# Tiled products of each group in one run, masks behind them, and the q and k tiles in the pairs of banks

## The chip, the cores and the metric

The kernel runs on one core of one Trainium2 chip. The metric is the device time of one execution in microseconds; three runs of the kernel before gave 271.86, 273.83 and 273.94 us, a median of 273.83. The engines are named as in the profile: PE is TensorE (PEld its weight loads), DVE VectorE, ACT ScalarE, POOL GpSimd, SP SyncE.

## The reference

Two transformer layers on x of 4 x 256 tokens x 256 channels, with 16 heads of 16 channels in each. Layer 0 is adaptive-norm attention with 4 shared key heads, rotary positions and a sparse mask. Layer 1 is attention with normalized queries and keys and an additive mask (all zero in these inputs), followed by an MLP of 1024 hidden channels.

```python
# layer 0
h = (x - mu) * rsqrt(var + eps) * (1 + scale) + shift
q, k, v = heads(h @ Wq.T), heads(h @ Wkd.T @ Wku.T), heads(h @ Wkd.T @ Wvu.T)
scores = where(mask, -inf, rope(q) @ rope(k).T / 4)      # 256 x 256 for each head
x = x + (softmax(scores) @ v) @ Wo.T
# layer 1
q, k, v = split((ln(x) * (scale1 + 1) + shift1) @ Wqkv.T + bias)
scores = (q / |q| * sm) @ (k / |k|).T + attn_bias
x = x + ((softmax(scores) @ v) @ Wproj.T + bproj) * gamma1
x = x + (gelu((ln(x) * (scale2 + 1) + shift2) @ Wfc1.T + bfc1) @ Wfc2.T + bfc2) * gamma2
```

## The kernel before

**Units and groups.** The attention of one batch element in one layer is a unit k: units 0 to 3 are layer 0, 4 to 7 layer 1. The 16 heads of a unit are handled in four groups g of four heads. All engines run their own written order of the same units; semaphores join them. In the text n is k + 1, nn is k + 2 and p is k - 1: a unit carries, between its own groups, the preparation of the next two units and the end of the one before.

**Two sets of scores.** A softmax needs the maximum of each query row, and the kernel needs the probabilities with the keys on the partitions. So it computes the scores twice. `scores(k, g)` (L1031) has queries on the partitions; DVE takes its row maxima in `maxima` (L720) and writes their negatives beside the queries in `stack`. `shifted_queries(k, g)` (L1047) transposes queries and maxima into the bank OB, ACT copies them to `q2` (`take_shifted`, L499), and `scores_T(k, g)` (L1059) then gives the scores less their maxima with keys on the partitions. ACT takes their exponential (`exps`, L503), two heads at a time. `outputs(k, g)` (L1081) multiplies by the values, and a column of ones gives the sum. ACT copies the result (`take_outputs`, L510), PE transposes it back (`transposed_outputs`, L1098), and DVE divides (`divide`, L729). The scores of a group are computed two groups ahead of its `scores_T`.

**Tiles of the array.** `scores` and `scores_T` contract over 32 rows for each of four heads (row tiles, 32x128 in the profile); `outputs` gives 32 columns for each of four heads (column tiles, 128x32). Everything else on PE uses the whole array: transposes, projections, the fills (`fill`, L1003, which transposes `stack` into the q and k tiles), and in layer 0 the masks. A mask is a product of an identity with the mask's values; in layer 0 it opens the accumulation of `scores` (`open_scores`, L1018) and of `scores_T`, and the products of the heads are added to it. In layer 1 the masks are left out by a branch ahead of unit 3, when the mask given is zero.

**Banks.** PSUM has eight banks of 512 columns. Six are three pairs, which `pair_order` (L73) gives out in turn: two uses by `scores_T`, two by `scores`, one by `project_outputs` in each unit, and a few others. A use waits until the use three places before it was taken (`take_pair`, L913; `pair_consumed`, L904): an `st` pair by its exponential, an `s` pair by its maxima. Bank OB holds the outputs and, in its second half, the shifted queries, so `shifted_queries(k, g)` also waits for the division two groups back. Bank XB serves norm, projection, fill and gathered outputs in turn (`xb_order`, L48), each waiting for ACT's copy of the one before.

**Order on PE in one unit.** In `unit` at L1128: `scores_T(k, 0)`, transposes of the outputs, `scores(k, 2)`, shifted queries, gathered outputs of unit p, `outputs(k, 0)`; then `scores_T(k, 1)`, transposes, `project_outputs(p)`, the transposed norm, shifted queries, `scores(k, 3)`, `outputs(k, 1)`, `fill(n, 0)`; and so on. So between the shifted transposes of a group and the `scores_T` that needs their copy lie, as a rule, a `scores` and an `outputs`. ACT (`unit`, L518) takes both exponentials of a group one behind the other and the outputs at the group's end. On DVE (`unit`, L788) the two `maxima` of a group stand together and the division of the group behind them; in layer 1 `prepare` and the head norms (L699 to L712) work on unit nn.

**Prologue.** DVE does `maxima(0, 0)`, `prepare(1, 1)`, `norm_stats(2)` and then `maxima(0, 1)` (L857 to L865); PE opens the masks of `scores(0, 0)` early (L1228).

## Time and profile before

| | before |
|---|---|
| median of 3 runs | 273.83 us (271.86 to 273.94) |
| profiled execution | 274.07 us, span 271.8 us |
| mean granted TensorE clock | 0.979 |
| busy: PE, PEld | 254.2 us (94%), 176.3 us (65%) |
| busy: DVE, ACT, POOL | 184.8 (68%), 142.8 (53%), 79.4 us (29%) |
| chain that ended last, by engine | PE 78%, DVE 12%, issue 3%, DMA 2%, ACT 2% |
| `maxima` L725 | 128 instructions, 67.5 us |
| `exps` L507 | 64 instructions, 55.3 us |
| `scores_T` L1076, `outputs` L1094 | 512 products each, 34.1 and 31.5 us |

The span is the time from the first to the last instruction of the core. Busy time is the time in which an engine had an instruction in it; products on PE overlap, since each starts before the last has drained, so the distance between the starts of two operations tells more than their durations. The chain is followed back from the last instruction: at each step to what released it, or to the instruction before it on its engine. The units of the loop lie between about 25 and 220 us; behind them comes the MLP, whose products fill PE.

### The profile page before, as it was taken

Reading aid. Unit: us, or ns where it says so; the run is one execution under the profiler, and the core shown is the slowest. Engines: PE = TensorE matmul, PEld = TensorE weight load, DVE = VectorE, ACT = ScalarE, POOL = GpSimd, SP = SyncE. Lnnn points to the kernel's source line nnn. Section 1 sums busy time; section 2 is a strip of 40 time slices with the busy share of each in tenths; the row PEclk is TensorE's granted clock in tenths of the full one; section 3 lists DMA queues with packets and bytes.
Section 4 is the critical chain, followed back from the end, with each engine's and each line's share of the span. In section 5 each row is a group of like instructions: output and inputs, shape, how many; then the busy total and the mean of one; then the engine's idle time right before and its main releaser. Section 6 shows DMA issues by size and latency. Waiting matters only on the chain.

```text
span 271.8 us, 6171 instructions
## 1 busy us (share of the span) xinstructions
PE 254.2 (94%) x2453; PEld 176.3 (65%) x2453; DVE 184.8 (68%) x511; ACT 142.8 (53%) x260; POOL 79.4 (29%) x130
## 2 busy tenths in 40 slices
PE   7986799989998999999999999999879899999995
PEld 2644356657655755775675566566546588999995
DVE  2488225777696534676787889789965747977482
ACT  2241345545554454556777677777777475234150
POOL 3324801093779332303233330432200110200000
PEclk9998599999999999999999999999999999999999
DMA  6993007004100000000000000000000000101011
GB/s 195 349 331 92 0 11 301 4 0 121 40 0 2 1 2 2 0 2 0 2 0 2 1 2 0 4 0 2 2 0 4 0 2 0 40 1 41 0 39 46
DMA packets 8205, 11.16 MB, mean 41 GB/s; under 512 B 1512, under 2 KB 7024, under 8 KB 8048
## 3 DMA queue, kind: packets, MB, share of 16 engines
q1 hardware_dynamic: 7472, 10.67, 12.0%
q8 instruction: 22, 0.36, 0.5%
q10 hardware_dynamic: 704, 0.08, 0.2%
q14 instruction: 7, 0.06, 0.1%
HBM read 9.69 MB, written 1.06 MB: 40 GB/s over the span
## 4 chain that ended last, share of the span: by engine, by line
PE 78%; DVE 12%; issue 3%; DMA 2%; ACT 2%; SPq 1%; POOL 1%; DVEq 0%
PE ps L993 10%; PE ps L1076 10%; PE ps L1094 9%; PE ps L1214 9%; PE ps L1200 7%; PE ps L1042 6%; PE ps L999 5%; PE ps L1124 5%; DVE stack L725 4%; PE ps L1066 4%; PE ps L1101 4%; PE ps L1055 3%; PE ps L1024 3%; DMA vaug<-in_hide_k_d 2%; PE ps L969 2%
## 5 line engine op out<-in xcount | busy, mean ns | idle before, releaser
L725 DVE TENSOR_REDUCE stack<-ps 128x2 f32<-128x324 f32 (+1 forms) x128 | 67.5, 586 | 33.6 <-PE ps L1042 33.5
L507 ACT ACTIVATE prob<-ps 128x768 f32<-128x768 f32 (+1 forms) x64 | 55.3, 915 | 32.4 <-PE ps L1076 32.4
L1076 PE MATMUL ps<-q,qk 32*128 32x256 f32 (+1 forms) x512 | 34.1, 381 | 0.1
L1094 PE MATMUL ps<-prob,vaug 128*32 128x256 f32 (+1 forms) x512 | 31.5, 364 | 1.5 <-issue 0.5
L1076 PEld LDWEIGHTS ps<-q,qk 32*128 32x128 f32 x512 | 23.8, 189 | 11.1 <-issue 10.1
L341 POOL TENSOR_SCALAR var_eps<-mv 128x2 f32<-128x2 f32 x12 | 2.7, 222 | 95.0 <-DVE mv L661 95.0
L564 ACT ACTIVATE prob<-ps,bfc_sb 128x256 f32<-128x256 f32 x32 | 14.6, 478 | 23.9 <-PE ps L1200 23.6
L993 PE MATMUL ps<-wqkv_sb,hT 128*128 128x512 f32 (+1 forms) x64 | 23.0, 492 | 0.0
L1094 PEld LDWEIGHTS ps<-prob,vaug 128*32 128x32 f32 x512 | 14.0, 110 | 13.0 <-issue 6.0
L501 ACT ACTIVATE q<-ps 128x256 f32<-128x256 f32 x32 | 12.2, 383 | 17.0 <-PE ps L1055 16.8
L512 ACT ACTIVATE oT_raw<-ps 128x256 f32<-128x256 f32 x32 | 12.3, 384 | 13.1 <-PE ps L1094 13.1
L1200 PE MATMUL ps<-h_hi,w_lo 128*128 128x256 f32 x64 | 18.7, 293 | 0.0
L1214 PE MATMUL ps<-w_hi,g_lo 128*128 128x256 f32 x64 | 18.5, 288 | 0.0
L1214 PE MATMUL ps<-w_hi,g_hi 128*128 128x256 f32 x64 | 18.1, 283 | 0.0
L1214 PE MATMUL ps<-w_lo,g_hi 128*128 128x256 f32 x64 | 18.1, 283 | 0.0
L732 DVE RECIPROCAL den<-ps 128x8 f32<-128x8 f32 x32 | 6.5, 204 | 17.0 <-PE ps L1101 16.7
L1200 PE MATMUL ps<-h_hi,w_hi 128*128 128x256 f32 x64 | 18.1, 283 | 0.0
L1200 PE MATMUL ps<-h_lo,w_hi 128*128 128x256 f32 x64 | 18.1, 283 | 0.0
L999 PE MATMUL ps<-ident,stack 128*128 128x128 f32 x104 | 17.4, 287 | 0.4 <-DVE stack L691 0.2
L1066 PE MATMUL ps<-hide,ident_b 128*128 128x384 bf16 x64 | 14.1, 346 | 2.5 <-DVE stack L725 2.5
L999 PEld LDWEIGHTS ps<-ident,stack 128*128 128x128 f32 x104 | 10.9, 141 | 7.5 <-issue 3.2
L1055 PE MATMUL ps<-ident,stack 128*128 128x128 f32 x64 | 13.1, 286 | 2.7 <-DVE o L737 2.7
(123 smaller groups left out, 507.2 us busy)
## 6 DMA issues: line engine op xcount, KB each, us to landing
w_ada_sb<-in_w_ada1T SPq DMA_DIRECT2D x1, 1536.0 KB, 9.0
w_ada_sb<-in_wfc1T SPq DMA_DIRECT2D x1, 1024.0 KB, 5.3
gamma<-gamma_dram SPq DMA_DIRECT2D x1, 1024.0 KB, 6.9
w_ada_sb<-in_wfc2T SPq DMA_DIRECT2D x1, 1024.0 KB, 5.6
wqkv_sb<-in_wqkvT SPq DMA_DIRECT2D x2, 384.0 KB, 9.2
out<-xs SPq DMA_DIRECT2D x3, 256.0 KB, 2.1
xs<-in_x SPq DMA_DIRECT2D x2, 256.0 KB, 3.6
w_ada_sb<-in_w_adaT SPq DMA_DIRECT2D x1, 512.0 KB, 4.1
```

The costliest lines, as they stand in the source:

```text
L507: nc.scalar.activation(prob[:, g % 2, 2 * a:2 * a + 2, 0:cols], ps[:, bank:bank + 2, 0:cols], ACT.Exp, scale=scale).then_inc(exp_done, 1)
L564: nc.scalar.activation(gT[:, f, :], ps[:, bank, col:col + T], ACT.Gelu_apprx_tanh, bias=bfc1_sb[:, f:f + 1]).then_inc(gelu_done, 1)
L725: nc.vector.tensor_reduce(stack[:, k % 2, :, GROUP * g + 2 * a + j, D], ps[:, bank_of(*use) + j, 0:cols].rearrange("p (t k) -> p t k", t=N ...
L993: last = mm(ps[:, bank, col:col + n1 - n0], hT[:, c, t * P:(t + 1) * P], w[:, c, n0:n1], start=c == 0, stop=c == NC - 1)
L999: last = tr(ps[:, bank, at * T + t * P:at * T + (t + 1) * P], stack[:, n % 2, t, first:first + GROUP, :].rearrange("p h s -> p (h s)"), id ...
L1042: last = mm(ps[:, bank, col:col + k1 - k0], queries[slot(j), t * P:(t + 1) * P], keys_of[slot(j), k0:k1], start=not opened, stop=not opene ...
L1055: last = tr(ps[:, OB, T + t * P:T + (t + 1) * P], stack[:, k % 2, t, GROUP * g:GROUP * (g + 1), :].rearrange("p h s -> p (h s)"), ident[:])
L1066: mm(ps[:, bank, 0:3 * P], ident_b[:], hide[:, 1, :], start=True, stop=False)
L1076: last = mm(ps[:, bank, col:col + T - q0], qk[slot(j), key_at(k, g), kt * P:(kt + 1) * P], q2[slot(j), g % 2, q0:T], start=not opened, sto ...
L1094: last = mm(ps[slot(j), OB, q0:T], vaug[L][:, k % 2, kt, j if L == 0 else GROUP * g + j, :], prob[:, g % 2, j, kt * T:kt * T + T - q0], st ...
L1200: last = mm(ps[:, bank, col:col + T], w[:, c, f * P:(f + 1) * P], h[:, i % 2, c, :], start=c == 0 and w is w1_lo, stop=c == NC - 1 and h i ...
L1214: last = mm(ps[:, FC2_BANK + t, 0:C], g[:, f, t * P:(t + 1) * P], w[:, f, :], start=f == 0 and g is g_lo, stop=f == NF - 1 and w is w2_lo)
```

## The change

On PE the products in row and column tiles of a group stand together: `tiled` calls `scores_T(k, g)`, the `outputs` of the group before, and `scores` two groups ahead. Whole-array work follows in one run. The mask of `scores` no longer opens the accumulation but closes it (`mask_scores`); that of `scores_T` still opens it. `outputs`, and with it `take_outputs`, `transposed_outputs` and `divide`, come one group later than before. `gathered_outputs(p)` moves from group 0 to group 1, just ahead of `project_outputs(p)`.

The fills of all units but the first leave XB for the pairs of banks, with semaphores of their own. On ACT the copy of the outputs stands between a group's two exponentials. On DVE a division stands between a group's two `maxima`; `residual`, `norm_stats` and `norm_apply` move by some places, and in the prologue `maxima(0, 1)` comes ahead of `norm_stats(2)`. `norm_stats` writes its waiting memsets to a tile of its own.

```diff
@@ pair_order, xb_order
         for g in range(NG):
             order += [("st", k, g, a) for a in range(2)]
+            u = k + (g + 2) // NG
+            if u < UNITS:
+                order += [("s", u, (g + 2) % NG, a) for a in range(2)]
+            if g == 0 and layer(k) == 1:
+                order.append(("fill", k, 3))
             if g == 1:
                 order.append(("projected", p) if p >= 0 else ("ada1",))
+            if g > 0 and n < UNITS:
+                order.append(("fill", n, g - 1))
...
@@ ACT
             def unit(k):
                 n, nn, p = k + 1, k + 2, k - 1
                 exps(k, 0, 0)
+                if p >= 0:
+                    take_outputs(p, 3)
                 exps(k, 0, 1)
                 if n < UNITS and layer(n) == 1:
                     take_qkv(n, 2)
                 take_shifted(k, 1)
+                if layer(k) == 1:
+                    take_fill(k, 3)
+
+                exps(k, 1, 0)
+                take_outputs(k, 0)
+                exps(k, 1, 1)
                 if p >= 0:
                     take_gathered(p)
-                take_outputs(k, 0)
-                if layer(k) == 1:
-                    take_fill(k, 3)
-
-                exps(k, 1, 0)
-                exps(k, 1, 1)
+                if n < UNITS:
+                    take_fill(n, 0)
                 take_shifted(k, 2)
                 take_norm(nn)
...
@@ DVE
             def unit(k):
                 n, nn, p = k + 1, k + 2, k - 1
                 maxima(k, 2, 0)
+                if p >= 0:
+                    divide(p, 3)
                 maxima(k, 2, 1)
                 if n < UNITS and layer(n) == 1:
                     head_norms_newton()
                     head_norms_scale()
+                    norm_stack(n, 0)
+                    norm_stack(n, 1)
+
+                maxima(k, 3, 0)
                 divide(k, 0)
...
@@ PE
+            def mask_scores(k, g, masked):
+
+                banks = [bank_of("s", k, g, j // 2) + j % 2 for j in range(GROUP)]
+                if layer(k) == 0:
+                    for j, bank in enumerate(banks):
+                        last = mm(ps[:, bank, 0:NT * SPAN], ident_b[:], hide[:, 0, 0:NT * SPAN], start=False, stop=True)
+                        if j % 2 == 1:
+                            last.then_inc(pair_written, 1)
...
+            def tiled(k, g, masked):
+
+                scores_T(k, g, masked)
+                if g > 0:
+                    outputs(k, g - 1)
+                elif k > 0:
+                    outputs(k - 1, 3)
+                u, h = k + (g + 2) // NG, (g + 2) % NG
+                if u < UNITS:
+                    scores(u, h, masked)
+                    mask_scores(u, h, masked)
+
             def unit(k, masked):
                 n, nn, p = k + 1, k + 2, k - 1
-                scores_T(k, 0, masked)
+                tiled(k, 0, masked)
                 if p >= 0:
                     transposed_outputs(p, 3)
                 if n < UNITS and layer(n) == 1:
                     project_qkv(n, 2)
-                scores(k, 2, masked)
                 shifted_queries(k, 1)
+                if layer(k) == 1:
+                    fill(k, 3)
+
+                tiled(k, 1, masked)
                 if p >= 0:
                     gathered_outputs(p)
-                outputs(k, 0)
-                if layer(k) == 1:
-                    fill(k, 3)
-
-                scores_T(k, 1, masked)
                 transposed_outputs(k, 0)
                 if p >= 0:
                     project_outputs(p)
                 else:
                     setup_layer1()
-                transposed_norm(nn)
-                shifted_queries(k, 2)
-                scores(k, 3, masked)
-                outputs(k, 1)
                 if n < UNITS:
                     fill(n, 0)
-
+                shifted_queries(k, 2)
+                transposed_norm(nn)
+
+                tiled(k, 2, masked)
                 transposed_outputs(k, 1)
-                scores_T(k, 2, masked)
                 if nn < UNITS:
                     project_qkv(nn, 0)
+                elif n == UNITS:
+                    fc1(0, range(0, 2))
                 shifted_queries(k, 3)
                 if n < UNITS:
-                    scores(n, 0, masked)
                     fill(n, 1)
-                else:
-                    fc1(0, range(0, 2))
-                outputs(k, 2)
-
-                scores_T(k, 3, masked)
+
+                tiled(k, 3, masked)
...
```

## Rows read from the trace of the kernel before

**Rows 1.** Stretches: bounds, length, then busy us of each engine, PE clock, DMA share, GB/s
```profile
25.00:35.20 10.20, 8.69 (x66) 4.43 (x67) 2.96 (x7) 2.28 (x4) 8.04 (x14) 0.50 0.00 0
156.00:179.40 23.40, 23.30 (x232) 14.32 (x227) 19.96 (x51) 17.39 (x30) 7.07 (x9) 1.00 0.01 2
179.40:201.20 21.80, 19.97 (x220) 12.87 (x216) 19.70 (x52) 16.21 (x28) 4.71 (x5) 1.00 0.01 2
201.20:219.80 18.60, 16.41 (x180) 11.31 (x176) 11.14 (x29) 12.46 (x20) 2.22 (x3) 1.00 0.00 1
```
**Rows 2.** Timeline of PE, unit 5: start us, us, engine, line, operation
```profile
155.28 1.15 PE L1076 MATMUL ps<-q,qk 32*128 32x256 f32 x16
156.35 0.44 PE L1101 MATMUL ps<-ident,oT_raw 128*128 128x128 f32 x2
...
158.45 0.51 PE L1042 MATMUL ps<-qr 32*128 32x256 f32 x8
158.89 0.44 PE L1055 MATMUL ps<-ident,stack 128*128 128x128 f32 x2
...
161.45 1.15 PE L1076 MATMUL ps<-q,qk 32*128 32x256 f32 x16
...
167.76 1.15 PE L1076 MATMUL ps<-q,qk 32*128 32x256 f32 x16
...
170.66 0.38 PE L1055 MATMUL ps<-ident,stack 128*128 128x128 f32 x2
170.97 0.51 PE L1042 MATMUL ps<-qr 32*128 32x256 f32 x8
...
172.09 1.07 PE L1094 MATMUL ps<-prob,vaug 128*32 128x256 f32 x16
173.10 1.15 PE L1076 MATMUL ps<-q,qk 32*128 32x256 f32 x16
...
178.60 1.15 PE L1076 MATMUL ps<-q,qk 32*128 32x256 f32 x16
```
**Rows 3.** Timeline of ACT in unit 5
```profile
162.62 1.94 ACT L507 ACTIVATE prob<-ps 128x1024 f32<-128x1024 f32 x2 [0.20 <-PE ps L1076]
...
170.86 0.60 ACT L482 ACTIVATE raw<-ps 128x512 f32<-128x512 f32 x1
171.35 0.38 ACT L501 ACTIVATE q<-ps 128x256 f32<-128x256 f32 x1
172.20 0.60 ACT L490 ACTIVATE qr<-ps 128x512 fp32r<-128x512 f32 x1 [0.47 <-PE ps L999]
...
173.23 0.39 ACT L512 ACTIVATE oT_raw<-ps 128x256 f32<-128x256 f32 x1 [0.16 <-PE ps L1094]
```
**Rows 4.** Timeline of DVE from group 3 of unit 5 into unit 6
```profile
177.09 2.49 DVE L725 TENSOR_REDUCE stack<-ps 128x2 f32<-128x512 f32 x4 [0.92 <-PE ps L1042]
179.49 0.68 DVE L696 TENSOR_REDUCE ss<-raw_a 128x32 f32<-128x512 f32 x1
...
180.68 0.18 DVE L701 TENSOR_SCALAR ss<-ss 128x64 f32<-128x64 f32 x1
...
181.90 0.23 DVE L706 SCALAR_TENSOR_TENSOR nt_a<-rs 128x64 f32<-128x64 f32 x1
```
**Rows 5.** Timeline of POOL in group 3 of unit 5
```profile
177.04 0.72 POOL L361 TENSOR_TENSOR raw<-raw,qv_bias_sb 128x256 f32<-128x256 f32 x1 [3.57 <-ACT raw L482]
177.85 1.04 POOL L363 TENSOR_TENSOR raw_a<-raw 128x512 f32<-128x512 f32 x1
```
**Rows 6.** Timeline of PE in unit 2, layer 0
```profile
99.54 0.82 PE L1066 MATMUL ps<-hide,ident_b 128*128 128x384 bf16 x4
100.29 0.94 PE L1076 MATMUL ps<-q,qk 32*128 32x256 f32 x16
```
**Rows 7.** Timeline of PE at the start of unit 0
```profile
24.68 1.17 PE L1066 MATMUL ps<-hide,ident_b 128*128 128x384 bf16 x4 [2.08 <-DVE stack L725]
...
34.92 1.06 PE L1076 MATMUL ps<-q,qk 32*128 32x256 f32 x16
```

More of the change, by code:

```diff
@@ L85, in pair_order @@
                 order.append(("count",))
-            u = k + (g + 2) // NG
-            if u < UNITS:
-                order += [("s", u, (g + 2) % NG, a) for a in range(2)]
             if (k, g) == (UNITS - 1, 2):
@@ L91, in pair_order @@
     return order + [("projected", UNITS - 1)]
+ACT_USES = ("st", "fill", "fc1")
 XI = {use: n for n, use in enumerate(xb_order())}
@@ L98 @@
 PI = {use: n for n, use in enumerate(PAIR_USES)}
-DI = {use: n for n, use in enumerate(use for use in PAIR_USES if use[0] not in ("st", "fc1"))}
+DI = {use: n for n, use in enumerate(use for use in PAIR_USES if use[0] not in ACT_USES)}
+FI = {use: n for n, use in enumerate(use for use in PAIR_USES if use[0] == "fill")}
 def bank_of(*use):
@@ L276, in wait_taken @@
                 engine.wait_ge(ob_taken, OI[use] + 1)
+            elif use in FI:
+                engine.wait_ge(fill_taken, FI[use] + 1)
             else:
@@ L794, in unit @@
                     head_norms_scale()
-                divide(k, 0)
-                if k == 1:
-                    count_biased(0)
-                if n < UNITS and layer(n) == 1:
                     norm_stack(n, 0)
                     norm_stack(n, 1)
+                maxima(k, 3, 0)
+                divide(k, 0)
+                maxima(k, 3, 1)
                 if p >= 0:
@@ L804, in unit @@
                     take_ada1()
-                maxima(k, 3, 0)
-                maxima(k, 3, 1)
+                if k == 1:
+                    count_biased(0)
+                norm_stats(k + 3)
+                if n < UNITS:
+                    maxima(n, 0, 0)
                 divide(k, 1)
+                if n < UNITS:
+                    maxima(n, 0, 1)
                 if k == 1:
@@ L812, in unit @@
                     split_h(k - (UNITS - 2))
-                norm_stats(k + 3)
+                norm_apply(k + 3)
+                prepare(nn, 0)
                 if n < UNITS:
-                    maxima(n, 0, 0)
-                norm_apply(k + 3)
+                    maxima(n, 1, 0)
+                divide(k, 2)
                 if n < UNITS:
-                    maxima(n, 0, 1)
-                divide(k, 2)
-                prepare(nn, 0)
+                    maxima(n, 1, 1)
                 if k == 0:
@@ L859, in _ @@
             prepare(1, 1)
+            for a in range(2):
+                maxima(0, 1, a)
             dve.wait_ge(x_rest_in, 16)
@@ L863, in _ @@
             nc.vector.tensor_scalar(sm_l[:], scale_sb[:], 4.605170185988092, None, ALU.min).then_inc(sm_min, 1)
-            for a in range(2):
-                maxima(0, 1, a)
             norm_apply(2)
@@ L904, in pair_consumed @@
             def pair_consumed(use):
-                if use[0] == "fc1":
+                if use[0] == "fill":
+                    pe.wait_ge(fill_taken, FI[use] + 1)
+                elif use[0] == "fc1":
                     pe.wait_ge(gelu_done, EARLY)
@@ L1171, in unit @@
                     project_qkv(nn, 1)
+                if n < UNITS:
+                    shifted_queries(n, 0)
+                    fill(n, 2)
+                else:
+                    fc1(0, range(2, 4))
                 if k == 0:
@@ L1175, in unit @@
                     count_biased()
-                if n < UNITS:
-                    shifted_queries(n, 0)
-                    scores(n, 1, masked)
-                    fill(n, 2)
-                    outputs(k, 3)
-                else:
-                    fc1(0, range(2, 4))
             def fc1(i, hidden):
```

97 lines of the change are left out of this document (43 added, 54 removed).

## The prediction, made before the changed kernel was run

> **What bounds the kernel now.** I read the chain of work that ended last, then busy time by unit of the loop, then one unit engine by engine. The chain lies mostly on PE. In a unit of the second layer PE is busy 23.30 of 23.40 us, DVE 19.96 and ACT 17.39 [rows 1]: PE is full, but DVE has only some 15% to spare. Between 25.0 and 35.2 us the granted clock is 0.50, which is 1.2 GHz; in the later units it is 1.00, or 2.4 GHz [rows 1]. Ahead of that stretch PE was idle for 2.08 us, waiting for `maxima` on DVE [rows 7].
>
> **What a switch costs.** In one uniform run a round of four tile products of 256 columns takes 0.216 us, as a whole-array product of that size does: eight of them, two transposes of 0.11 and 0.15 of leaving and entering fill the 2.10 us from 156.35 to 158.45 [rows 2]. Four rounds of `scores_T` would be 0.86, yet the next operation starts 1.07 later (155.28 to 156.35): 0.21 is switching, in the first round and behind the last. `outputs` takes 1.01 (172.09 to 173.10), so 0.14. `scores` of layer 1 takes 0.44 (158.45 to 158.89), two rounds of half that stream, so about 0.22. Entering from whole-array work costs 0.09 more (two transposes take 0.31 and not 0.22, 170.66 to 170.97), and the first transpose behind a tiled run about 0.06. An excursion out of whole-array work and back is 0.15 plus its own 0.21, 0.14 or 0.22. The direct neighbours at 172.09 and 173.10, column tiles and then row tiles, pay the inner shares alone.
>
> **Edit 1, the run of tiled products.** Three excursions per group are 1.02 us, less 0.15 for each direct neighbour; one excursion with three members is 0.15 + 0.57 = 0.72. A unit of layer 1 has three direct neighbours already and saves 4 x 0.30 - 0.45 = 0.75; one of layer 0 has one and saves 1.05. Over eight units this is 7 us, if nothing waits.
>
> **Edit 2, the order around it, layer 1.** One group laid out, its zero at the start of `scores_T`. `scores_T` ends at 1.07, `outputs(g-1)` at 2.07. The first `exps` starts 1.17 after `scores_T` (161.45 [rows 2], 162.62 [rows 3]) and takes 1.02, so it ends at 2.20. The second tile of `scores` stands three pair uses behind the first of `scores_T` and waits for it: 2.25 in place of 2.07. `scores` ends at 2.69. On ACT `take_outputs` now stands between the two `exps`; it begins 1.14 after `outputs` (172.09, 173.23), at 2.21, and the second exponential runs 2.49 to 3.52.
> *Groups 2 and 3.* Two transposes 0.27, projection 1.72, two shifted transposes 0.22, four of `fill` 0.44, entry 0.09: PE could open the next `scores_T` at 5.44. But that needs the copy of the shifted queries, on ACT behind the copy of the projection. The latter starts 0.20 after the shifted transposes begin (170.66, 170.86), the former 0.49 later and takes 0.38 [rows 3]. With the shifted transposes at 4.69 it ends at 5.76. Before, `scores` and `outputs` stood in between and hid it. DVE is as late: `fill` is now a pair use, so the next `scores_T` needs both maxima tiles of this group taken, where it needed one. They start at 2.82; four reduces take 2.49 and the division in their midst 0.51 [rows 4], to 5.8. Either way the group takes 5.85, and it took 5.34 and 5.50 [rows 2].
> *Group 1.* `project_outputs` stands two transposes behind `gathered_outputs`, whose copy waits for the second exponential: ACT is free at 3.42, a 512-column copy of 0.60 ends at 4.02, and PE, at 3.40, waits 0.66. Projection 1.73, `fill` 0.44: 6.24. ACT copies the fill in two parts (0.60 [rows 3], and a smaller one), begun at 6.4 and 6.9, and only then the shifted queries, 7.2 to 7.6, while PE has 0.66 of transposes and an entry to do: another 0.65. The group takes 7.64, and took 6.31.
> *Group 0.* Behind group 3 DVE owes `prepare` and the head norms. The projection's copy ends at 5.5 there, bias and squares on POOL take 1.9 (0.72, 1.04 and gaps [rows 5]), DVE's sum 0.68 and eight small dependent steps 2.0 (five take 1.22, 180.68 to 181.90 [rows 4]): 10.2, which is 4.35 in the next group. From there two reduces 1.2, then the division 0.5, which now comes behind them, and only then the shifted transposes (6.1); the second pair of reduces ends at 7.3. The group takes 7.4, and took 6.17.
> Such a unit: 7.4 + 7.64 + 5.85 + 5.85 = 26.7 against 23.3, **+3.4**, for units 4 and 5. Unit 6 has no projection to lie over the DVE chain, so its groups 2 and 3 stay at 5.85: 26.7 against 21.8 [rows 1], **+4.9**. Unit 7 laid out alike (5.85, 6.65, 5.2, and 3.7 to its last `outputs`) gives 21.4 against 18.6, **+2.8**.
>
> **Layer 0.** `scores_T` 0.87 (0.94 to its modelled end), masks 0.75 with entry [rows 6], `outputs` about 0.8, half of its second key tile being absent. The masks ahead of `scores_T` don't need the shifted copy, so they lie over it. What stays: 0.18 for the exponential and 0.6 for the gathered copy per unit and more; in group 0 of units 1 and 2 the shifted transposes wait 1.1 for the division behind the maxima, where part of such a wait was there before; ahead of unit 3 the load of the flag has nothing queued in front, 0.6. Group by group units 0 to 3 then take 98.6 against 97 up to unit 4: **+1.6**, taken between -3 and +5.
>
> **Edit 3, the prologue.** `maxima(0, 1)` now comes ahead of `norm_stats(2)` (about 1.0 on DVE), and masks follow their scores. I get the first masks of `scores_T` at 24.0 in place of 24.68, with PE idle 0.8 in place of 2.08. Whether the clock still falls no row says. In unit 7 PE idled 2.2 of 18.6 us in pieces, and the clock stayed 1.00 [rows 1]. I take that it stays. Then: masks to 24.75, `scores_T` to 25.6, its first exponential to 26.5, `scores` and masks 1.27 to 27.86, shifted 0.22, a wait for maxima to 28.8, masks to 29.5: the second `scores_T` begins there and not at 34.92 [rows 7], **-5.4**. At 1.2 GHz it would be about -1.3.
> The new semaphores and `wait_stats` cost nothing: the waits were there, and the memsets lie in DVE's step waits.
>
> **A rule of the skill.** Rows 2 show each change between tilings as 0.1 to 0.2 us. The Trainium skill (TensorEngine Tiling (Array Packing), Key Properties) says that changing the tiling mode drains the engine. By that alone fewer changes are pure gain, which is rival A. Rows 1 show DVE and ACT at 20.0 and 17.4 of 23.4 us behind PE. The same page of the Trainium skill (Performance Considerations, PSUM Bottleneck) says that tiling speeds up TensorE but not the evacuation of PSUM, which can become the bottleneck. By this rule the change gives its saving back.
>
> **Sum** on the profiled execution of 274.07 (a span of 271.8 and 2.3 around it): -5.4 + 1.6 + 3.4 + 3.4 + 4.9 + 2.8 = +10.7. That execution lies 0.24 above the median of 273.83, so the forecast is 284.6.
>
> **Rivals.** (A) *PE's switches alone count; faster.* 274.1 - 7 - 5.4 = 261.7. For it: PE is 99% busy in units 4 and 5, and a direct change is seen to be cheaper. Against it: four operations now stand right behind the copy that they need. It decides below 1.6 us of new waits per unit (12.4 over 8); I count over 4 in layer 1. (B) *DVE is not late.* The chain into group 0 and the bare divisions of units 6 and 7 vanish, 1.5 x 3 + 1.2 x 3 = 8: 276.5. For it: small steps could run in gaps ahead of the maxima. Against it: DVE's 20 us per unit. (C) *The clock falls anyway* between 25 and 35 us, 4.1 more: 288.6. For it: PE still waits about 1.0 for the first exponential and 0.7 for maxima there. (D) *A direct change costs what two do*, 7 more: 291.5. Against it: 172.09 to 173.10.
>
> **How the numbers follow.** Forecast 0.57, A 0.11, B 0.13, C 0.16, D 0.03. The range 276 to 290 takes the forecast, C and the larger part of B. A measurement of this kernel can tell about 1% from no change; 271.1 to 276.6 is such a time. To it go 0.07 of B, which lies on that bound, and 0.01 of A: same 0.08, faster 0.10, slower 0.82.
>
> **What would show it.** Right: `outputs` and `scores` follow `scores_T` with no entry between; in layer 1 groups 2 and 3 take 5.8 to 5.9, group 1 about 7.6, group 0 about 7.4; PE idles ahead of `project_outputs` for the gathered copy, and ahead of `scores_T` for the shifted copy or for DVE; the clock is 1.0 at 25 to 35 us. Wrong: units of layer 1 at 23.3 or less (A), group 0 near 5.9 (B), a clock of 0.50 near 30 us (C), direct changes of more than 0.25 (D).

## The result and the profile after

The changed kernel takes 293.02 us (median of four executions, 291.88 to 297.90) beside 273.88 for the one before on the same chip (median of four, 271.86 to 279.15). Some executions of either kernel run longer at a lower clock, and without these the ratio is 1.0673, 95% interval 1.0613 to 1.0733. It is slower, as forecast, but by 19 us and not by 11, and it lies outside the range of 276 to 290. The profiled execution is the one of 293.56 us, with a span of 291.6.

The profile's page: busy time by engine, and the chain that ended last, by engine.
```profile
PE 250.2 (86%) x2453; PEld 177.9 (61%) x2453; DVE 189.6 (65%) x511; ACT 140.8 (48%) x260; POOL 78.7 (27%) x130
...
PE 56%; DVE 17%; ACT 15%; issue 4%; POOL 2%; DMA 2%; SPq 1%; DVEq 0%
```
PE is busy 4 us less than before (254.2), part of it because the prologue now runs at the higher clock, and it holds only 56% of the chain. Stretches of the changed kernel, columns as in [rows 1]; the last three are units 5, 6 and 7 up to the last `outputs`:
```profile
25.00:35.20 10.20, 8.32 (x115) 5.16 (x115) 5.43 (x18) 3.89 (x7) 8.58 (x16) 1.00 0.00 0
159.86:187.00 27.14, 23.02 (x224) 14.54 (x225) 21.76 (x50) 17.02 (x31) 7.03 (x10) 1.00 0.01 2
187.00:213.99 26.99, 20.14 (x217) 13.35 (x217) 20.93 (x51) 16.03 (x29) 6.12 (x7) 0.99 0.01 1
213.99:237.55 23.56, 19.42 (x203) 13.15 (x203) 10.82 (x28) 14.66 (x23) 2.19 (x3) 0.94 0.00 1
```
The clock is 1.00 where it was 0.50. Unit 5 takes 27.1 us where it took 23.3, and PE is idle for 4.1 of them. Timeline of PE in unit 5:
```profile
159.86 1.15 PE L1090 MATMUL ps<-q,qk 32*128 32x256 f32 x16 [0.32 <-DVE stack L729]
160.93 1.07 PE L1108 MATMUL ps<-prob,vaug 128*32 128x256 f32 x16
162.20 0.51 PE L1040 MATMUL ps<-qr 32*128 32x256 f32 x8 [0.19 <-ACT prob L510]
162.63 0.44 PE L1115 MATMUL ps<-ident,oT_raw 128*128 128x128 f32 x2
162.91 1.89 PE L999 MATMUL ps<-wqkv_sb,hT 128*128 128x256 f32 x8
166.00 0.41 PE L1069 MATMUL ps<-ident,stack 128*128 128x128 f32 x2 [1.20 <-DVE o L741]
...
167.15 1.15 PE L1090 MATMUL ps<-q,qk 32*128 32x256 f32 x16 [0.31 <-DVE stack L729]
...
171.27 1.99 PE L1138 MATMUL ps<-wproj_sb,w_ada_sb 128*128 128x256 f32 x8 [0.47 <-ACT w_ada_sb L519]
...
175.03 1.15 PE L1090 MATMUL ps<-q,qk 32*128 32x256 f32 x16 [0.68 <-ACT q L504]
...
181.02 1.15 PE L1090 MATMUL ps<-q,qk 32*128 32x256 f32 x16 [0.39 <-ACT q L504]
```
`outputs` now follows `scores_T` without an entry between, and every group has its wait: for the division, for the gathered copy, for the shifted copy, and in each run of tiled products for the exponential. Over the whole kernel these are among the largest (waits: us in total, times, longest):
```profile
PEld ps L1069 <- DVE stack L729: 18.9, 15, 2.7
PE ps L1069 <- DVE o L741: 12.2, 9, 2.1
PE ps L1040 <- ACT prob L510: 6.8, 29, 1.1
PEld ps L1138 <- ACT w_ada_sb L519: 5.5, 8, 0.7
```

The time from one `scores_T` to the next, from the timelines (the last of unit 7 runs on into the closing stage and is left out):
```
            before: groups 0 to 3        after: groups 0 to 3
unit 0      9.14 7.23 5.96 6.24          5.06 6.88 6.20 6.89
unit 1      5.97 7.26 5.96 6.23          5.64 8.21 6.20 8.98
unit 2      6.85 7.26 6.39 6.78          5.65 8.21 6.59 6.74
unit 3      6.73 7.26 5.72 5.17          6.41 8.21 6.28 5.57
unit 4      6.17 6.31 5.33 5.51          7.30 7.88 5.99 5.99
unit 5      6.17 6.31 5.34 5.51          7.29 7.88 5.99 5.99
unit 6      6.17 6.31 4.58 4.82          7.29 7.88 5.91 5.90
unit 7      5.28 6.31 4.45               6.91 6.90 5.31
```

### The profile page after: what moved, and what is told of

It reads as the page before. It is cut to its first block, busy times and chain, and to the rows that moved or that the text cites. A ratio compares the mean times of both kernels' runs of the same rounds, so it can differ in the third digit from the quotient of the medians.

```text
span 291.6 us, 6167 instructions
## 1 busy us (share of the span) xinstructions
PE 250.2 (86%) x2453; PEld 177.9 (61%) x2453; DVE 189.6 (65%) x511; ACT 140.8 (48%) x260; POOL 78.7 (27%) x130
## 4 chain that ended last, share of the span: by engine, by line
PE 56%; DVE 17%; ACT 15%; issue 4%; POOL 2%; DMA 2%; SPq 1%; DVEq 0%
ACT prob L510 10%; PE ps L1090 10%; DVE stack L729 9%; PE ps L1232 8%; PE ps L1218 8%; PE ps L999 6%; PE ps L1040 6%; PE ps L1138 5%; PE ps L1080 3%; PE ps L1050 3%; PE ps L1005 2%; DMA vaug<-in_hide_k_d 2%; PE ps L1115 1%; ACT w_ada_sb L519 1%; PE ps L1069 1%
## 5 line engine op out<-in xcount | busy, mean ns | idle before, releaser
L729 DVE TENSOR_REDUCE stack<-ps 128x2 f32<-128x324 f32 (+1 forms) x128 | 69.4, 586 | 47.7 <-PE ps L1050 28.1
L510 ACT ACTIVATE prob<-ps 128x768 f32<-128x768 f32 (+1 forms) x64 | 58.4, 915 | 24.8 <-PE ps L1090 24.7
L1090 PEld LDWEIGHTS ps<-q,qk 32*128 32x128 f32 x512 | 24.5, 188 | 15.0 <-DVE stack L729 5.8
L1069 PE MATMUL ps<-ident,stack 128*128 128x128 f32 x64 | 12.6, 279 | 12.2 <-DVE o L741 12.2
L480 ACT ACTIVATE raw<-ps 128x384 f32<-128x384 f32 (+1 forms) x16 | 8.7, 544 | 27.5 <-PE ps L999 27.5
L1069 PEld LDWEIGHTS ps<-ident,stack 128*128 128x128 f32 x64 | 7.4, 140 | 21.5 <-DVE stack L729 18.9
L1005 PE MATMUL ps<-ident,stack 128*128 128x128 f32 x104 | 16.4, 277 | 0.8 <-ACT qk L499 0.7
L1040 PE MATMUL ps<-qk 32*128 32x162 f32 x256 | 13.3, 320 | 3.7 <-ACT prob L510 3.7
L673 DVE TENSOR_SCALAR xn<-xs,mv,rstd 128x256 f32<-128x256 f32 x24 | 13.6, 607 | 3.6 <-POOL rstd L342 3.6
```

The source lines that it names most:

```text
L510: nc.scalar.activation(prob[:, g % 2, 2 * a:2 * a + 2, 0:cols], ps[:, bank:bank + 2, 0:cols], ACT.Exp, scale=scale).then_inc(exp_done, 1)
L729: nc.vector.tensor_reduce(stack[:, k % 2, :, GROUP * g + 2 * a + j, D], ps[:, bank_of(*use) + j, 0:cols].rearrange("p (t k) -> p t k", t=N ...
L1005: last = tr(ps[:, bank, at * T + t * P:at * T + (t + 1) * P], stack[:, n % 2, t, first:first + GROUP, :].rearrange("p h s -> p (h s)"), id ...
L1040: last = mm(ps[:, bank, col:col + k1 - k0], queries[slot(j), t * P:(t + 1) * P], keys_of[slot(j), k0:k1], start=t == 0, stop=t == NT - 1 a ...
L1069: last = tr(ps[:, OB, T + t * P:T + (t + 1) * P], stack[:, k % 2, t, GROUP * g:GROUP * (g + 1), :].rearrange("p h s -> p (h s)"), ident[:])
L1090: last = mm(ps[:, bank, col:col + T - q0], qk[slot(j), key_at(k, g), kt * P:(kt + 1) * P], q2[slot(j), g % 2, q0:T], start=not opened, sto ...
```

## The experiments

Groups are named as in this table, and "group 0" without more is that of units 4 and 5. The chips of the experiments ran the kernel before in 275.5 to 276.4 us (medians), so ratios are compared: the changed kernel stands at 1.067. In the diffs "..." leaves out what stays.

**e1: the prologue's order alone.**
```
-            norm_stats(2) ... sm_l ...
-            for a in range(2):
-                maxima(0, 1, a)
+            for a in range(2):
+                maxima(0, 1, a)
+            norm_stats(2) ... sm_l ...
```


> The kernel before, with one edit: in DVE's prologue the four reductions of maxima(0, 1) stand ahead of norm_stats(2) and the clamp of the scale, as in the changed kernel. Masks stay ahead of their scores, no tiled run. Theory (the prologue's gain is DVE's order, and it pays because PE's idle ahead of the first masks of scores_T shrinks and the clock stays at 2.4 GHz over 25 to 35 us): the second scores_T starts at 30 us in place of 34.92, and the kernel takes 269 us. Rival 1 (the clock falls anyway, or it stays only with masks behind their scores): 272.5 to 273. Rival 2 (the later norm_apply(2) hurts unit 0): 274 or more.

Measured: 272.66 us, ratio 0.9842 (0.9789 to 0.9896). The same stretch as before, and the PE operation that followed an idle time of 2.08 us in [rows 7]:
```profile
25.00:35.20 10.20, 8.53 (x104) 5.06 (x105) 5.36 (x18) 3.90 (x7) 7.90 (x14) 1.00 0.00 0
```
```profile
25.06 0.81 PE L1066 MATMUL ps<-hide,ident_b 128*128 128x384 bf16 x4 [1.07 <-DVE stack L725]
```
The idle time fell by half, the clock stayed at 2.4 GHz in this stretch, and group 0 of unit 0 took 5.88 in place of 9.14. So DVE's order is what brings the gain. The whole executions agree: the mean granted clock was 0.982 to 1.000 in the six of e1 and 0.970 to 0.991 in the eleven of the kernel before beside them. The second `scores_T` began at 31.68 and not at the expected 30, since `outputs(0, 0)` still stands in that group. With h1 below this is the fastest kernel of the study: one reordering of DVE that takes the gain in the prologue and none of the change's costs.

**h1: the whole prologue on the kernel before.** `scores(0, 0)` and `scores(0, 1)` with their masks behind them and the wider first key tile, beside the edit of e1:
```
-            banks = open_scores(0, 1, True) ... fill(0, 2) ... scores(0, 1, True, banks)
+            fill(0, 2) ... scores_then_masks(0, 1)
```


> The kernel before with the whole prologue of the changed one: the reductions of maxima(0, 1) ahead of norm_stats(2) as in run e1, and in the prologue the masks of the scores behind the scores themselves, which then include the first SPAN keys of tile 0. Theory (the gain is the clock that DVE's order keeps; the masks' place adds what PE waits less at the start): the first scores_T starts 0.5 to 0.9 us earlier than in e1 (25.8), the rest of unit 0 alike, 268.5 to 269.5 on a chip where before takes 274, ratio 0.980. Rival (the masks filled PE's waits for the fills; behind them they lengthen its path): 0.2 to 0.8 us slower than e1, ratio 0.987.

Measured: ratio 0.9893 (0.9857 to 0.9930). The first `scores_T` began at 26.32 and not before 25.80, and the clock fell in this stretch for 3.4 us:
```profile
25.00:35.20 10.20, 8.01 (x84) 4.48 (x88) 5.00 (x18) 3.23 (x7) 7.38 (x14) 0.83 0.01 2
```
The theory falls: the gain is DVE's order, and the place of the masks adds nothing to it. Whether it costs anything the two overlapping intervals leave open. PE's idle time ahead of the first masks of `scores_T` was 0.68 here, shorter than in e1, and the clock fell all the same, if for less long than the 10.2 us of the kernel before. So a shorter idle time ahead of these masks goes with the end of the long fall, but it alone does not keep the clock up.

**e2: the shifted copy first on ACT.**
```
-                if nn < UNITS:
-                    take_qkv(nn, 0)
                 take_shifted(k, 3)
+                if nn < UNITS:
+                    take_qkv(nn, 0)
```
and alike in the other groups; in group 1 PE also runs `shifted_queries` ahead of `fill`.


> The changed kernel, with one edit: ACT copies the shifted queries ahead of the projection (take_qkv) or the fill that stands beside it, in every group, and in group 1 PE runs shifted_queries ahead of fill. Theory (forecast's step: in groups 2 and 3 of layer 1 DVE is as late as the copy, in group 1 only the copy of the fill stands in front): group 1 of units 4 and 5 loses 0.5 of its 7.88 us, groups 2 and 3 stay at 5.9 to 6.0, layer 0 loses 0.3 per group at most; 289 us. Rival 1 (ACT's order alone holds groups 2 and 3): these fall to 5.5, and the kernel takes 285. Rival 2 (DVE's division holds the shifted transposes anyway): no change, 292 to 293.

Measured: ratio 1.0767 (1.0702 to 1.0831). Groups 2 and 3 stayed at 5.90 and 6.03, as the forecast's "either way" has it, and group 1 fell to 7.65. But group 0 rose to 7.89, which no theory had: the projection's copy came later, POOL's squares behind it, and the head norms and the division behind those. This also shows the chain into group 0, by making it longer.

**e3 and g0: the head norms out of the way of the division.** e3 moves `head_squares(n, 1)` and all of the norms behind `maxima(k, 2, 1)` of the next unit; g0 moves two newton steps alone:
```
 unit(k), at its end:   head_norms_start()
-                       head_norms_newton()
-                       head_norms_newton()
 unit(k), behind maxima(k, 2, 1):
+                    head_norms_newton()
+                    head_norms_newton()
                     head_norms_newton()
```


> The changed kernel, with one edit: for units of layer 1 DVE runs head_squares(n, 1) and the whole chain of the head norms in the next unit, behind maxima(k, 2, 1), in place of at the end of the unit ahead of maxima(k, 2, 0) and divide(p, 3). Theory (in group 0 the division waits behind the head norms, which wait for POOL's squares): group 0 of units 4, 5 and 6 falls from 7.3 to about 6.1 us, the other groups stay, 289.5 us. Rival (the chain is only moved: norm_stack is then late for fill(n, 0) in group 1, or the reductions of group 0 pay): group 1 grows by what group 0 loses, 292 to 294.

> The changed kernel, with one edit: head_squares and the start of the head norms stay at the end of DVE's unit, the two head_norms_newton there move behind maxima(k, 2, 1) of the next unit, where the third one stands. Run e3, which moved the squares too, took group 0 to 6.0 us and group 1 to 9.65. Theory (only what DVE does after the squares arrive and before the division counts; POOL's wait is hidden): group 0 of units 3 to 6 falls to 6.2 us, group 1 grows by at most 0.5 as the stack and the maxima behind it come later: 290.5. Rival (any DVE work taken out of the one group comes back in the next): group 1 takes 9 and more, 293 to 295.

Measured: e3 1.0854 (1.0789 to 1.0918), groups 6.00 and 9.65; g0 1.0821 (1.0746 to 1.0897), groups 6.00 and 9.15. Group 0 fell as its theory said, so the norms ahead of the division are what held it; group 1 took everything back, as the rivals said. The sum of groups 0 and 1 was 15.17 in the changed kernel, and 15.65 and 15.15 here. Part of what the whole times grew by is the clock: between the prologue and the closing stage it was at 0.50 for 13.6 us in e3's profile and for 10.2 in g0's, against 3.4 in the changed kernel's.

**e4: the gathered transposes at the end of group 0.**
```
                     fill(k, 3)
+                if p >= 0:
+                    gathered_outputs(p)
                 tiled(k, 1, masked)
-                if p >= 0:
-                    gathered_outputs(p)
```
and `take_gathered(p)` on ACT ahead of `exps(k, 1, 0)`.


> The changed kernel, with one edit: gathered_outputs(p) stands at the end of group 0, behind fill(k, 3), and its copy on ACT ahead of exps(k, 1, 0), in place of group 1 behind the tiled run and the second exponential. Theory (PE waits ahead of project_outputs because the copy stands behind the second exponential): that wait of 0.7 goes and the copies behind it come earlier; group 1 of units 4 and 5 falls from 7.88 to about 6.8 us, of which 0.44 goes over to group 0 as the transposes, unless PE waited there; 288 us. Rival (the copy ahead of the first exponential delays it, or the transposes wait for division (p, 3) in group 0): 292 to 294.

Measured: ratio 1.0652 (1.0600 to 1.0704). Group 1 went to 7.39 and group 0 to 7.36, a gain of 0.4 per unit, not the 1.1 less 0.44 expected. In the whole time it can't be seen.

**f1, f2, f5: DVE's reductions made short.** In layer 1 only 64 of 256 columns are reduced, which leaves work out:
```
-            ps[:, bank_of(*use) + j, 0:cols].rearrange(...)
+            ps[:, bank_of(*use) + j, 0:cols].rearrange(...)[:, :, 0:(SPAN, 64)[layer(k)]]
```
f1 does this to the changed kernel, f2 to the one before, f5 to e2.


> The changed kernel, but for units of layer 1 DVE's maxima reduce only the first 64 of each 256 columns (a maximum over a part of the keys: this leaves computation out), so that a reduction takes some 0.2 us in place of 0.6. Every wait stays. Theory (in the changed kernel DVE is late, as a chain of reductions, division and head norms that begins only behind the tiled run): group 0 of units 4 to 6 falls from 7.3 to below 6.5 us, and the sum of a unit of layer 1 from 27.2 to 25 or less; groups 2 and 3 fall only to some 5.7, since the copy of the shifted queries on ACT is as late there. 284 us. Rival (PE's waits for ACT alone bind, and DVE's time is hidden behind them): units stay at 27, 291 us or more.

> The kernel before with the same short reductions in layer 1. Theory (PE is full there and DVE is not waited for): units 4 and 5 stay at 23.3 us, 274 us, within 1% of the kernel before. Rival (DVE is waited for there as well, in part): 22.9 or less per unit, 271.

> The changed kernel with the short reductions of layer 1 and with ACT's copy of the shifted queries ahead of the copies of projection and fill, as in the run e2. Theory (groups 2 and 3 are held by DVE and ACT at once, each of which alone gives little back): groups 2 and 3 of layer 1 fall to 5.5 us, which is PE's own work and its waits for the exponential, units 4 and 5 to 24.5, the kernel to 282. Rival (something else holds them, the waits for the exponentials): they stay above 5.8.

Measured: f1 1.0429 (1.0312 to 1.0545), groups 6.32, 7.88, 5.99, 5.99 and 4.92, 4.93 for the last two of unit 6; f2 1.0044 (1.0000 to 1.0088), units 4 and 5 at 23.33 as before; f5 1.0430 (1.0337 to 1.0524), groups 7.09, 7.14, 5.89, 5.72. Taking 6.4 us of reductions from a unit of layer 1 changes nothing in units 4 and 5 of the kernel before and some 7 us in the whole of the changed one (the difference of the ratios of f1 and of the change): DVE became a bound only by the new order. It holds group 0, and groups 2 and 3 of unit 6. In units 4 and 5 groups 2 and 3 have a second holder, ACT: neither f1 nor e2 frees them, and both together gain 0.3 in group 3. The forecast of 5.5 for f5 missed, and its rows tell why. Timeline of PE, then of ACT, f5:
```profile
184.99 0.38 PE L1070 MATMUL ps<-ident,stack 128*128 128x128 f32 x2
...
185.21 0.60 PE L1006 MATMUL ps<-ident,stack 128*128 128x128 f32 x4
185.41 0.38 ACT L504 ACTIVATE q<-ps 128x256 f32<-128x256 f32 x1 [1.68 <-PE ps L1070]
...
185.94 0.50 PE L1091 MATMUL ps<-q,qk 32*128 32x256 f32 x4
```
ACT was idle and took the copy at once, and still 0.95 us pass from the shifted transposes to the next `scores_T`, with 0.66 of transposes to cover them. Before, `scores` and `outputs` stood in between.

**f3: POOL's bg products later.**
```
             pool.wait_ge(gamma_in, 16)
+            pool.wait_ge(stack_ready, NT * 4)
             for b in range(B):
```


> The changed kernel, with one edit: POOL waits for the last rope_stack (of unit 3, tile 1) before it makes its eight bg products and the fill of vaug that follows. Theory (in group 3 of unit 1 DVE's rope_stack took 4.1 us and not 1.6 because POOL ran these products beside it): that group falls from 8.98 to about 6.8 us, and the four operations of the rope take 0.3 to 0.5 us each as elsewhere; what DVE does in unit 2, group 0 (reductions) is slowed less; 291 us. Rival (the group is long for its own waits): it stays at 9, 293 us.

Measured: group 3 of unit 1 took 6.89 in place of 8.98, and no other group of layer 0 grew. Timeline of DVE in the changed kernel, with POOL's beside it:
```profile
71.59 1.01 DVE L685 TENSOR_TENSOR raw_a<-raw,rope 128x320 f32<-128x320 f32 x1
72.52 1.61 DVE L688 TENSOR_TENSOR raw_b<-raw,rope 128x160 f32<-128x160 f32 x2
74.17 0.83 DVE L691 TENSOR_TENSOR stack<-raw_a,raw_b 128x256 f32<-128x256 f32 x1
74.92 0.74 DVE L695 TENSOR_TENSOR stack<-raw_a,raw_b 128x64 f32<-128x64 f32 x1
...
70.74 4.84 POOL L423 TENSOR_TENSOR bg<-out_bias_sb,gamma 128x256 f32<-128x256 f32 x6
```
and of DVE in f3:
```profile
70.52 0.48 DVE L686 TENSOR_TENSOR raw_a<-raw,rope 128x320 f32<-128x320 f32 x1
70.92 0.55 DVE L689 TENSOR_TENSOR raw_b<-raw,rope 128x160 f32<-128x160 f32 x2
71.50 0.42 DVE L692 TENSOR_TENSOR stack<-raw_a,raw_b 128x256 f32<-128x256 f32 x1
71.85 0.22 DVE L696 TENSOR_TENSOR stack<-raw_a,raw_b 128x64 f32<-128x64 f32 x1
```
Beside POOL's products each of these takes two to three times as long and more. So does `norm_apply` just ahead of them, which reads one tensor of SBUF and two columns of statistics: 1.52 us for its two instructions, and 0.73 in f3. The Trainium skill (SBUF — State Buffer, Who interferes with whom) says that a VectorE instruction with two SBUF inputs contends with a GpSimd instruction that reads SBUF; the trace agrees. The whole time shows no gain, 1.0723 (1.0598 to 1.0849): in the profiled execution the clock was at 0.50 for 10.2 us between 205 and 223 us, where the changed kernel's shows 3.4. Group 3 of unit 6 took 7.14 and group 1 of unit 7 8.10 there, in place of 5.90 and 6.90.

**f4: `scores` split around `outputs`.** In layer 1 the run is `scores_T`, half of `scores`, `outputs`, the other half:
```
+                if early:
+                    scores(u, h, masked, 0)
                 ... outputs(k, g - 1)
-                scores(u, h, masked)
+                scores(u, h, masked, 1 if early else None)
```


> The changed kernel, with one edit in units of layer 1: the tiled run is scores_T, the first half of scores (two of its four banks), outputs, the second half of scores. The number of changes between row and column tiles stays; two of four row tiles run at a time, so scores takes about 0.43 us longer on PE. Theory (DVE's work starts 1.4 us earlier where it was held by scores standing behind outputs, and only groups that DVE alone holds gain): groups 2 and 3 of unit 6 fall from 5.9 to 5.4, those of units 4 and 5, which the copy on ACT holds as well, go to 6.1 to 6.4, the kernel stays within 1% of the changed one, 291 to 294. Rival (the late start of the reductions is what costs everywhere): groups 0 to 3 fall together, 287 or less.

Measured: ratio 1.0563 (1.0487 to 1.0639). Groups 2 and 3 of unit 6 fell to 5.18, and so did group 0 of unit 7 (from 6.91); those of units 4 and 5 rose to 6.08, group 0 stayed: as the theory said, apart from sizes. An earlier start of the reductions helps only where DVE alone holds the group.

**h2: the mends together.** e2, e4, f3 and g0 in one kernel.


> The changed kernel with four edits at once: the copy of the shifted queries first on ACT (e2), the gathered transposes and their copy at the end of group 0 (e4), the newton steps of g0, and POOL's bg products behind the rope of unit 3 (f3). Theory (each wait was shadowed by another, so that single edits gave back nothing and together they do): group 0 about 6.6, group 1 about 7.0, groups 2 and 3 5.9, units 4 and 5 25.4 in place of 27.2, the kernel 285, still slower than before because PE's own path with its waits for exponentials is 5.7 a group and not 5.4. Rival (DVE's sum of work in the loop behind the tiled run is the bound): units at 27, 291.

Measured: ratio 1.0693 (1.0617 to 1.0770), groups 7.20 and 8.34, a sum of 15.54. The theory fell: in e2 the copies' order had delayed the squares and with them group 0, which works against g0, and something in group 1 was still missing from the account.

**j1 and j2: one POOL operation moved.** The timeline of DVE in the changed kernel, unit 5, and of POOL:
```profile
165.77 1.28 DVE L729 TENSOR_REDUCE stack<-ps 128x2 f32<-128x512 f32 x2
166.97 1.12 DVE L710 SCALAR_TENSOR_TENSOR nt_a<-rs 128x64 f32<-128x64 f32 x1
168.12 0.23 DVE L711 TENSOR_TENSOR nt_b<-nt_a,ss 128x64 f32<-128x64 f32 x1
...
165.51 1.27 POOL L352 TENSOR_TENSOR vaug<-raw_b,qv_bias_sb 128x512 f32<-128x512 f32 x1 [4.16 <-ACT raw_b L483]
166.74 1.27 POOL L367 TENSOR_TENSOR xs<-xs,bg 128x512 f32<-128x512 f32 x1
```
and in the kernel before:
```profile
159.35 2.49 DVE L725 TENSOR_REDUCE stack<-ps 128x2 f32<-128x512 f32 x4
161.75 0.21 DVE L706 SCALAR_TENSOR_TENSOR nt_a<-rs 128x64 f32<-128x64 f32 x1
...
159.23 1.28 POOL L354 TENSOR_TENSOR vaug<-raw_b,qv_bias_sb 128x512 f32<-128x512 f32 x1 [3.67 <-ACT raw_b L485]
160.47 1.27 POOL L369 TENSOR_TENSOR xs<-xs,bg 128x512 f32<-128x512 f32 x1
```
A step of 64 columns takes 1.12 us and ends with POOL's `add_bias`. Before, both POOL operations lay under the four reductions from PSUM, which took no longer for them (2.49 here, 2.49 in [rows 4]), and the step took 0.21. In g0 two steps stood there, 1.22 and 1.21. The edit, in j1 on top of g0, in j2 alone:
```
                     make_v(n)
-                add_bias(nn)
                 make_rstd(k + 3)
+                add_bias(nn)
```


> Run g0 (two head_norms_newton behind maxima(k, 2, 1)) with one more edit: POOL's add_bias(nn) stands behind make_rstd(k + 3) in place of right behind make_v(n). In g0 two newton operations took 1.21 us and not 0.23, one beside make_v and one beside add_bias. Theory (DVE's operations on SBUF wait for POOL's): one of the two goes, group 1 of units 4 and 5 falls from 9.15 to 8.2 us, group 0 stays at 6.0, 293 us on a chip where g0 takes 297. Rival (the 1.2 us come from the reductions just ahead, not from POOL): both stay, group 1 at 9.15.

> The changed kernel with the move of add_bias alone. Theory: the newton step behind maxima(k, 2, 1) falls from 1.12 to 0.23 us, and DVE is 0.9 us earlier in group 1, but there PE waits for ACT's copy of the gathered outputs, so group 1 stays at 7.9 and the kernel at 292 to 294. Rival (DVE's time counts here too): group 1 falls to 7.2, 290.

Measured: j1 1.0581 (1.0487 to 1.0675), groups 6.00 and 8.17; j2 1.0673 (1.0556 to 1.0790), groups 7.30 and 7.88. Both as their theories said. DVE and POOL in j1:
```profile
165.72 1.22 DVE L710 SCALAR_TENSOR_TENSOR nt_a<-rs 128x64 f32<-128x64 f32 x1
166.97 0.22 DVE L711 TENSOR_TENSOR nt_b<-nt_a,ss 128x64 f32<-128x64 f32 x1
...
165.59 1.27 POOL L352 TENSOR_TENSOR vaug<-raw_b,qv_bias_sb 128x512 f32<-128x512 f32 x1 [4.16 <-ACT raw_b L483]
...
176.87 1.27 POOL L367 TENSOR_TENSOR xs<-xs,bg 128x512 f32<-128x512 f32 x1
```
and the same step of DVE in j2, still right behind a reduction:
```profile
166.71 0.21 DVE L710 SCALAR_TENSOR_TENSOR nt_a<-rs 128x64 f32<-128x64 f32 x1
```
In j1 the step beside `make_v` stays slow, the one beside `add_bias` is gone; in j2 the step takes 0.21 in place of 1.12. It is a collision, not a cost of following a reduction. In the changed kernel as it stands it lies in the shadow of ACT's gathered copy, and j2 gains nothing.

**k1 and k2: the mends that don't work against each other, and the same with short reductions.** k1 is g0, e4, f3, j2, and e2 in group 1 only.


> The changed kernel with five edits: the newton steps of g0, the gathered transposes and their copy at the end of group 0 (e4), the copy of the shifted queries first in group 1 only (e2 in part), bg products late (f3), add_bias late (j2). Theory (groups 0 and 1 were held by DVE's head norms, by POOL beside them and by the gathered copy, one in the shadow of the other): groups 0 and 1 together fall from 15.2 to 13.6 us or less, group 3 of unit 1 to 6.9, the kernel to 284 or 285. Rival (DVE's sum of work holds them): 15 and more, 289.

> k1 with the short reductions of run f1 in layer 1 (this leaves computation out). Theory (what is left is PE with its waits for exponentials and the round trip of the shifted copy): groups 5.5, 6.9, 5.9, 5.9, a unit of 24.3, still over the 23.3 of the kernel before; 280 us. Rival (DVE alone made the tiled order slow): units at 23 or less, 275 or less.

Measured: k1 1.0387 (1.0323 to 1.0451), 285.6 us, groups 6.28, 7.88, 5.99, 5.99; k2 1.0163 (1.0085 to 1.0242), 279.2 us, groups 6.28, 6.64, 6.16, 5.99. One unit of k1, then of k2, columns as in [rows 1]:
```profile
156.17:182.32 26.15, 23.18 (x225) 14.40 (x225) 21.77 (x50) 16.86 (x31) 7.06 (x10) 1.00 0.01 2
```
```profile
153.38:178.44 25.06, 22.77 (x224) 14.66 (x225) 14.41 (x50) 16.63 (x31) 7.05 (x10) 1.00 0.01 2
```
k1's groups 0 and 1 came to 14.17, between theory and rival; its time lay 0.6 us above the 284 to 285 expected. k2's group 0 took 6.28 and not 5.5: the gathered transposes stand in it now. With DVE at 14.4 us of 25 the tiled order is still 1.7 us per unit behind the kernel before: PE is busy for 22.8 and waits 2.3, mainly for the exponential ahead of `scores` (four times) and for copies that it sends out and needs back within the group. k2's rival falls: DVE alone did not make it slow.

## Why the prediction was right in sign and short in size

Its terms against the two timelines, each from `scores_T` to `scores_T`:
```
                               forecast    measured
prologue                         -5.4        -4.9
layer 0, to scores_T(4, 0)       +1.6        +5.6
unit 4, unit 5                +3.4, +3.4  +3.8, +3.8
unit 6                           +4.9        +5.1
unit 7, to its last outputs      +2.8        +4.3
sum                             +10.7       +17.7
```
The rest of the 19.8 us between the two spans is the last store to `out`, which landed 4.2 us behind the last DVE operation, and 2.1 before. That is not the change's: in the other profiles of the study, f2 of the kernel before among them, it is either 2.1 to 2.2 or 3.6 to 4.4.

**Right.** The price of a change between tilings: `scores_T` takes 1.07 with a direct neighbour behind it. The gain of the prologue, whose cause e1 shows to be DVE's order. That the clock would stay was a choice for which the forecast had no row of such a case. It proved sound: from 25 to 35 us the clock is 1.00 in all fourteen profiles of the tiled order and in e1's, it falls for 10.2 us in the two with an idle time of 2.08 (the kernel before and f2), and for 3.4 in h1's. Layer 1, whose three steps hold with their numbers: the newton steps are done 4.26 us into group 0 (forecast 4.35), the shifted transposes start at 6.14 (6.1), the group takes 7.29 (7.4); PE waits for the gathered copy up to 4.12 in group 1 (4.06), and for the fill and shifted copies behind it, 7.88 (7.64); groups 2 and 3 are held by ACT and DVE alike, 5.99 (5.85), which e2, f1 and f5 bear out. The rule of the Trainium skill (TensorEngine Tiling (Array Packing), PSUM Bottleneck) that the evacuation of PSUM can become the limit is what f1 and f2 show: the same cut of DVE's work is worth nothing before and 7 us after.

**Wrong: the term of layer 0, "+1.6, taken between -3 and +5".** It missed by 4.0 us. Some 2.1 of them are one place, group 3 of unit 1: the forecast's account of layer 0 has no term for what POOL runs beside DVE's `norm_apply` and `rope_stack` there. f3 takes POOL's products away and the group gives 2.1 us back. The trace of the kernel before already held the collision, hidden because PE did not wait for DVE there:
```profile
70.75 5.88 POOL L425 TENSOR_TENSOR bg<-out_bias_sb,gamma 128x256 f32<-128x256 f32 x8
72.34 1.39 DVE L669 TENSOR_SCALAR xn<-xs,mv,rstd 128x256 f32<-128x256 f32 x2
75.96 1.08 DVE L684 TENSOR_TENSOR raw_b<-raw,rope 128x160 f32<-128x160 f32 x2
```
The same two operations take 0.73 and 0.55 in f3. Where the other 1.9 lie is not shown, since the forecast gives only a sum for layer 0. Over the other fourteen groups it would be 0.14 each, and that is the size by which groups 2 and 3 of layer 1 (5.99 and not 5.85) miss. There it is the hand-overs: the forecast let `scores` start 0.05 behind the end of the exponential, and in the trace it starts some 0.15 behind; it let the next `scores_T` start 0.09 behind the end of the shifted copy, and it starts some 0.15 behind. A layout with PE full can round these off; one in which PE waits three or four times a group pays them each time.

**Wrong: unit 7, "+2.8".** The forecast laid it out at 21.4 us and it took 23.56. Here the clock was most of the error. The stretch from 213.3 to 216.7 us was granted 0.50, and the first `scores_T` of unit 7 took twice its time:
```profile
213.99 2.09 PE L1090 MATMUL ps<-q,qk 32*128 32x256 f32 x16
```
That is 1.0 for this operation and some 0.3 for the next. The forecast gave the clock a step in the prologue, where PE idles less than before, and none in the units where PE idles more. Another 0.75 is the last stretch, from the last `scores_T` to the last `outputs`: 4.45 and not 3.7, with a wait of 0.51 for ACT's copy of the outputs in it. The term missed by only 1.5 and not by 2.2 because it was taken against 18.6 us, counted from 201.20, while the first `scores_T` of unit 7 of the kernel before began at 200.49: from there it took 19.3.

**The rivals.** A and B fall with group 0 at 7.3 and units at 27.2. C falls with the clock of 1.00 from 25 to 35 us. D falls with `scores_T` at 1.07. The change does save work on PE, but less than the forecast's 7 us. The 4 us between the two busy times mix it with the clock, which alone makes 3.5 us in unit 0 (27.07 busy before, 23.58 in e1). Beside e1, which has PE's old order at full clock, PE is busy 161.6 and not 164.5 us over units 0 to 6: 2.9 saved, where the forecast's shares for these units add up to 6.5. (Busy time counts the modelled drain ahead of each wait, so the work saved may be somewhat more.) The saving is worth nothing because PE was full only as long as every wait had something of another group laid over it. k1 and k2 say how much of the loss was in the order around the run: by the ratios the loss is 18.4 us of 274, k1 takes back 8 of it, k2 another 6, and 4.5 stay. k2 leaves work out, and the loss is counted against a kernel without the gain of the prologue: beside e1 (0.984) 9 us stay.

**Open.** Which of the waits left in k2 weighs most was not tried, nor whether the tiled run pays with more banks or with exponentials that start earlier. That f3's mend and the clock's falls in units 6 and 7 cancelled is argued from one profile of each. Why the clock fell in the prologue of h1 and not of e1 is open too.

## What to carry to other kernels

An order that makes an engine's products stand together also makes everything that consumes them wait together: lay out each round trip (product, copy, next product) and ask what covers it now. Where DVE work is moved, look at what POOL does in its new place: operations with both inputs in SBUF, and `norm_apply` too, were stretched by POOL's; reductions from PSUM were not. When several engines hold a group at once, single mends show nothing or move the wait to the next group, so take two away together before a cause is dismissed.

## What was not expected of the hardware

A DVE step of 64 columns took 1.12 to 1.28 us in place of 0.22 beside a POOL operation of 1.27 us. The Trainium skill (SBUF — State Buffer, Who interferes with whom) says that the one that comes second blocks for the whole instruction and that a tensor reduction never contends on this chip; the ends of the steps with POOL's and the unchanged reductions agree. The clock falls in other places from execution to execution: 3.4 us at 213 in the changed kernel, 6.8 at 79 and twice 3.4 between 219 and 230 in e2, none in k2 before the closing stage. But the places are not arbitrary. Ten of the profiles in the tiled order have three idle times of PE of 1.4 to 1.5 us between group 2 of unit 6 and group 1 of unit 7, where no projection covers DVE, and each of the ten has one to three falls of 3.4 us between 203 and 230 us. In f1, f4, f5 and k2 the same idle times are 0.7, and none of the four has a fall there. Ten profiles have an idle time of 2.1 us at the end of unit 1, and four of them (e2, e3, e4, f4) a fall at 77 to 79 us; the four in which it is 0.6 to 0.8 have none. This speaks for the falls being in part a cost of the change, paid where its waits are longest, though none of the experiments was made to test it. The kernel before is not free of them: f2 shows one of 3.4 at 86 us behind an idle time of 1.03. With the 2 us of the last store they spread the times of one kernel over 1 to 2% and hide mends of 2 us.
